# Half of the second layer norm's statistics taken off VectorE: a sum from the addition, squares on ScalarE, mean on GpSimd

## The chip, the cores and the metric

The program runs on all 8 NeuronCores of one Trainium2 chip, one launch, each core on its own inputs, with no traffic between them. The time is the device time of the slowest core in microseconds. Before the change three runs gave 623.22, 625.24 and 626.06 us (median 625.24).

## The reference, cut to what matters

Two blocks of a gated transformer work on 2048 tokens of 512 numbers (8 batches of 256). Every core computes the first mixing layer for all 2048 tokens, because the routing that follows chooses tokens over all of them; the later layers it computes for its own 256 tokens.

```python
def _layernorm(x, axis=-1, eps=1e-05):
    m = jnp.mean(x, axis=axis, keepdims=True)
    v = jnp.var(x, axis=axis, keepdims=True)
    return (x - m) / jnp.sqrt(v + eps)

x = x + tanh(g_xattn[0]) * conv_mixing(_layernorm(x), ctx)     # all 2048 tokens
x = x + tanh(g_ffn[0])   * expert_choice_ffn(_layernorm(x))    # <- the norm that the change touches
x = x + tanh(g_xattn[1]) * quantised_attention(_layernorm(x), ctx)
x = x + tanh(g_ffn[1])   * ternary_linear(x)
```

The norm in question is the second one. Its input x is the sum of the old x and the mixed rows; it needs a mean and a variance for each of the 2048 tokens, then a scaling, a transposition and the product with the router's weights.

## The kernel before, in words

Tokens lie in 16 tiles of 128 partitions by 512 numbers, all in the tile `sb_x`. Three programs follow one another: loading and transposing, the convolution (to about 295 us), and a long third one in which all else is interleaved. Each engine has its own written-out program, a loop over "beats" b = 0, 1, 2, ... The order on an engine is the order of the code in its loop; between engines only counting semaphores speak. An instruction that waits holds up all that is behind it on its engine.

The change lies in the first beats of the third program.

- **Beats 0 to 7 (the mixing, `MIX`)** take two tiles each, r = 2b and 2b+1. ScalarE copies the convolution's rows into a staging buffer (`stage_mixed`, L1341, two tiles ahead). TensorE turns them back into token order with four transposes (`back`, L956) into one of three PSUM banks. VectorE adds them to x (`add_mixed`, L1079) and takes the tile's statistics (`moments`, a bn_stats, L1085), one tile behind the addition.
- **Beside this, in every beat**, TensorE runs half of a value projection (`project`, four matmuls of 128x512 at L918), and from beat 2 on VectorE alternates between adding the bias to a projected tile of values (`take_values`, L1253) and keeping a running maximum of its magnitudes (`reach`, L1259), which ScalarE makes (`take_magnitudes`, L1350).
- **At the end of beat 5** VectorE turns the statistics of tiles 0 to 9 into mean and variance (`aggregate`: bn_aggr at L1091, plus epsilon at L1093), and GpSimd raises them to the power -1/2 (`deviations`, L848). At the end of beat 7 the same is done for tiles 10 to 15.
- **At the start of beat 7**, ahead of that beat's additions, VectorE normalises the first three tiles (`normalise`, L1104; the order is tiles 2 to 15, then 0 and 1, so the first eight that are normalised are all among tiles 0 to 9).
- **Beats 8 to 15 (the routing, `ROUTE`)**: TensorE transposes two normalised tiles (`norm_rows`, L969), projects values (L918) and computes the router's products (`logits`, L976), for which ScalarE first copies the transposed tile out of PSUM (`take_normed`, L1355). The transposes use the same three banks as the mixing, so `norm_rows(0)` and `norm_rows(1)` wait not only for their normalised tile but for the additions of tiles 13 and 14, which empty the banks.

GpSimd has little to do in these beats: at their start it splits the keys' bias into three bf16 parts (`split_bias`, five instructions, L857 to L865), then the two powers; from beat 16 on it places those parts for the key projection (`place_bias`, L871).

## Time and profile before

| quantity | value |
|---|---|
| median of three runs | 625.24 us (623.22 to 626.06) |
| the profiled execution | 627.58 us |
| its span, first to last instruction, slowest core (6) | 625.6 us (other cores 617.6 to 622.6) |
| TensorE busy | 558.9 us, 89% |
| VectorE busy | 533.0 us, 85% |
| ScalarE busy | 261.4 us, 42% |
| GpSimd busy | 259.2 us, 41% |
| mean granted clock of TensorE, core 6 | 0.973 of full speed |

All rows are of core 6 and of the profiled execution, with times from the start of its span. The busy shares are means over stages with different limits, so they say little on an edit that touches 25 us of 625. What counts is which engine the others wait for between 295 and 330 us, and which one after that.

### The profile page before, as it was taken

How to read it: one execution, taken by the hardware profiler on the slowest of the kernel's cores; microseconds unless marked ns; L12 is line 12 of the kernel's file. 1: busy time of each engine (PE TensorE's matmuls, PEld its weight loads, DVE VectorE, ACT ScalarE, POOL GpSimd, SP SyncE). 2: the span in 40 equal slices, each digit the busy share in tenths (PEclk: the TensorE clock that was granted, in tenths of full speed). 3: DMA queues.
4: the chain of work that ended last, by engine and by line, in shares of the span. 5: the costliest groups of instructions: out<-in, count | busy, mean ns of one | idle time of the engine just before them, and what ended most of it. 6: DMA issues, size and time to landing. Idle time of an engine off the chain costs nothing.

```text
span 625.6 us, 8640 instructions; the slowest of 8 cores (617.6 to 625.6 us)
## 1 busy us (share of the span) xinstructions
PE 558.9 (89%) x3297; PEld 379.9 (61%) x3297; DVE 533.0 (85%) x793; ACT 261.4 (42%) x292; POOL 259.2 (41%) x167
## 2 busy tenths in 40 slices
PE   1885799999999999997989998898999879888998
PEld 1552587787878878785657743344544445556665
DVE  2699599999998999998897349999889799899993
ACT  2655222232222222320423211114555658898981
POOL 1378986765676656730220100017667720300300
PEclk9999799999999999999899999998999979998999
DMA  6946069999786877871300500000000100000000
GB/s 198 260 115 120 2 82 135 124 102 116 109 100 120 80 109 89 102 82 21 80 1 2 186 0 1 1 0 2 0 1 1 48 20 2 2 3 1 1 19 18
DMA packets 24098, 38.37 MB, mean 61 GB/s; under 512 B 3605, under 2 KB 8469, under 8 KB 24058
## 3 DMA queue, kind: packets, MB, share of 16 engines
q1 hardware_dynamic: 24058, 37.83, 36.9%
q8 instruction: 26, 0.43, 0.3%
q14 instruction: 14, 0.11, 0.1%
HBM read 37.14 MB, written 0.69 MB: 60 GB/s over the span
## 4 chain that ended last, share of the span: by engine, by line
PE 27%; DVE 20%; issue 4%; ACT 1%; POOL 0%; DVEq 0%; ACTq 0%
PE psum L918 9%; DVE sb_work L1745 6%; PE psum L1594 2%; PE psum L1559 2%; PE psum L976 2%; PE psum L1548 2%; PE psum L945 2%; DVE sb_choice L1134 2%; PE psum L998 1%; DVE sb_x L1079 1%; PE psum L969 1%; DVE sb_stats L1085 1%; PE psum L1577 1%; DVE sb_work L1134 1%; DVE sb_v_top L1259 1%
## 5 line engine op out<-in xcount | busy, mean ns | idle before, releaser
L582 POOL TENSOR_TENSOR sb_region_c<-sb_region_a,sb_region_b 128x2048 f32<-128x2048 f32 x31 | 116.2, 3751 | 53.9 <-DVE sb_kv_low L639 53.3
L622 PE MATMUL psum<-sb_kv_high,sb_windows_high 128*128 128x512 f32 x320 | 125.9, 394 | 10.3 <-PEq L293 5.4
L918 PE MATMUL psum<-sb_region_d,sb_region_b 128*128 128x512 f32 x256 | 126.4, 619 | 3.3 <-DVE sb_work L1225 3.3
L571 ACT CAST sb_kv_high<-sb_region_c 128x2048 fp32r<-128x2048 f32 x31 | 59.1, 1908 | 162.7 <-PE psum L622 151.8
L622 PE MATMUL psum<-sb_kv_low,sb_windows_high 128*128 128x512 f32 x320 | 125.2, 391 | 0.0
L622 PE MATMUL psum<-sb_kv_high,sb_windows_low 128*128 128x512 f32 x320 | 125.0, 391 | 0.0
L1745 DVE TENSOR_SCALAR_CACHE_REDUCE sb_work<-psum,sb_small 128x1024 f32<-128x1024 f32 x64 | 79.7, 1276 | 1.9 <-PE psum L1548 1.4
L639 DVE TENSOR_TENSOR sb_kv_low<-sb_region_c,sb_kv_high 128x1792 fp32r<-128x1792 f32 x31 | 74.5, 2402 | 7.2 <-ACT sb_kv_high L571 7.2
L664 DVE TENSOR_TENSOR sb_region_c<-psum,sb_turned_ctx 128x2048 f32<-128x2048 f32 x31 | 71.0, 2291 | 7.5 <-PE psum L622 5.2
L622 PEld LDWEIGHTS psum<-sb_kv_high,sb_windows_high 128*128 128x128 f32 x320 | 60.4, 189 | 26.2 <-issue 13.8
L669 DVE TENSOR_REDUCE sb_region_a<-sb_region_c 128x256 f32<-128x2048 f32 x31 | 70.5, 2274 | 0.0
L918 PEld LDWEIGHTS psum<-sb_region_d,sb_region_b 128*128 128x128 f32 x256 | 45.2, 195 | 41.1 <-issue 37.3
L622 PEld LDWEIGHTS psum<-sb_kv_high,sb_windows_low 128*128 128x128 f32 x320 | 60.5, 189 | 12.7
L622 PEld LDWEIGHTS psum<-sb_kv_low,sb_windows_high 128*128 128x128 f32 x320 | 60.5, 189 | 12.4
L2044 ACT ACTIVATE sb_region_b<-sb_work,sb_small 128x2048 int16<-128x2048 f32 x32 | 64.1, 2005 | 8.2 <-DVE sb_small L1760 8.0
L879 POOL TENSOR_TENSOR sb_work<-sb_work 128x512 f32<-128x512 f32 x8 | 9.3, 1163 | 81.9 <-ACT sb_work L1364 81.9
L1559 PEld LDWEIGHTS psum<-sb_ident,sb_region_b 128*128 128x128 f16 x512 | 30.6, 99 | 17.1 <-issue 12.8
L1559 PE MATMUL psum<-sb_ident,sb_region_b 128*128 128x128 f16 x512 | 34.5, 221 | 3.7 <-ACT sb_region_b L2053 3.1
L589 POOL TENSOR_TENSOR sb_kv_low<-sb_region_c,sb_kv_high 128x256 fp32r<-128x256 f32 x31 | 26.4, 853 | 19.5 <-ACT sb_kv_high L571 19.5
L1350 ACT ACTIVATE sb_keys<-sb_region_c 128x512 f32<-128x512 f32 x16 | 10.1, 631 | 51.3 <-DVE sb_region_c L1253 51.3
L420 POOL TENSOR_TENSOR sb_x<-sb_x,sb_region_c 128x512 f32<-128x512 f32 x16 | 24.7, 1564 | 11.4 <-DVE sb_region_c L365 11.4
L2053 ACT COPY sb_region_b<-psum 128x1024 int32<-128x1024 int32 (+1 forms) x32 | 25.2, 789 | 4.0 <-PE psum L1559 4.0
(248 smaller groups left out, 826.6 us busy)
## 6 DMA issues: line engine op xcount, KB each, us to landing
sb_windows_high<-k_parts SPq DMA_DIRECT2D x32, 256.0 KB, 6.2
sb_windows_low<-k_parts SPq DMA_DIRECT2D x32, 256.0 KB, 8.0
sb_x<-x SPq DMA_DIRECT2D x4, 1024.0 KB, 12.9
sb_region_c<-ctx SPq DMA_DIRECT2D x16, 256.0 KB, 7.5
sb_turned_ctx<-ctx_turned SPq DMA_DIRECT2D x32, 128.0 KB, 3.4
sb_region_d<-L_xattn_Wkv SPq DMA_DIRECT2D x4, 512.0 KB, 4.2
sb_keys<-L_ffn_weight SPq DMA_DIRECT2D x1, 1024.0 KB, 8.6
sb_x<-L_ffn_expert_w SPq DMA_DIRECT2D x1, 1024.0 KB
```

Source lines behind the costliest of these rows:

```text
L571: nc.scalar.copy(m.kv_high[:, u, :], m.kv[:, u, :]).then_inc(kv_high, 1)
L582: nc.gpsimd.tensor_tensor(four(m.kv[:, g % 2, :]), v[:, :, g, :].unsqueeze(2).to_broadcast(shape), c[:, :, g, :].unsqueeze(3).to_broadcast ...
L589: nc.gpsimd.tensor_tensor(m.kv_low[:, u, chunk], m.kv[:, u, chunk], m.kv_high[:, u, chunk].bitcast(F32), ALU.subtract).then_inc(kv_low_las ...
L622: last = nc.tensor.matmul(m.psum[:, NC * u + lc, :], weights, rows[:, u, chunk], start=(mc == 0 and n == 0), stop=(mc == lc and n == len(p ...
L639: nc.vector.tensor_tensor(m.kv_low[:, u, chunk], m.kv[:, u, chunk], m.kv_high[:, u, chunk].bitcast(F32), ALU.subtract).then_inc(kv_low, 1)
L664: nc.vector.tensor_tensor(four(m.z), four(y), turned(g).unsqueeze(2).to_broadcast([P, CB, GW, GW]), ALU.mult).then_inc(gated, 1)
L669: nc.vector.tensor_reduce(out[:, :, g, :], four(m.z), AX.X, ALU.add).then_inc(mixed, 1)
L918: last = nc.tensor.matmul(out[:, u, :], cT[:, c, t, :], m.w_kv[:, c, column:column + D], start=(c == 0), stop=(c == NC - 1 and n < NT))
L1559: last = nc.tensor.transpose(T[i][:, j * P:(j + 1) * P], m.n_int[:, h % 2, i * half + j * P:i * half + (j + 1) * P].bitcast(FP16), m.ident ...
L1745: nc.vector.tensor_scalar(m.s_drained[:, h % 2, u * half:(u + 1) * half], S[u], m.q_scale[:, h:h + 1], None, ALU.mult, ALU.min, accum_out= ...
L2044: nc.scalar.activation(m.n_int[:, h % 2, :], m.s_drained[:, h % 2, :], ACT.Exp, bias=m.bias[:, h % 2:h % 2 + 1], scale=-1.0, accum_out=m.s ...
L2053: nc.scalar.copy(m.pT_words[:, h % 2, 0:banks, :], ps[:, 4:4 + banks, :].bitcast(I32)).then_inc(pT_first, 1)
```

## The change

Of the 16 tiles the even ones keep bn_stats and bn_aggr on VectorE. For the odd ones:

- the addition `add_mixed` itself also writes the sum of each row (`accum_out`) into `stats[:, r, 0]`;
- GpSimd makes minus the mean and the mean out of it, two instructions on 128x1 (`mean`), once the addition has signalled;
- ScalarE squares the tile with minus the mean as bias and sums (`squares`, 128x512, into a spare piece of `keys`);
- VectorE scales the sums of squares of all odd tiles of a group by 1/512 into the variances, inside `aggregate`, after a wait for ScalarE's semaphore `squares_done`.

The even tiles' bn_stats now follow the odd tile's addition, once a beat. GpSimd's `split_bias` moves from the start of the third program to beat 10. GpSimd's `mean` of a beat stands ahead of everything else that it does in that beat.

```diff
--- before.py
+++ after.py
@@ -220,6 +220,7 @@
 
     m.k_bias_given, m.k_bias_rest = keys[0:3, 1536:2048], keys[0:3, 6144:6656]
     m.k_bias_parts = [keys[0:3, at:at + 256].bitcast(BF16) for at in (6656, 6912, 7168)]
+    m.squares = keys[:, 7424:7936]
     m.raw, m.quant = (keys[:, at:at + NC * D].rearrange("p (c n) -> p c n", c=NC) for at in (2048, 4096))
     m.keysT = [t.bitcast(BF16).rearrange("p (t h k) -> p t h k", t=NT // 2, h=HEADS)[0:3 * HD] for t in (keys[:], m.region_a[:])]
 
@@ -725,6 +726,8 @@
     k_high = sem("k_high")
     k_rest = sem("k_rest")
     keysT_done = sem("keysT_done")
+    means_ready = sem("mixed_means_ready")
+    squares_done = sem("mixed_squares_done")
     magnitudes_ready = sem("magnitudes_ready")
     keysT_taken = sem("keysT_taken")
     last_step = sem("last_keys_step")
@@ -872,6 +875,12 @@
                 pool.wait_ge(step, 8 - n)
             nc.gpsimd.memset(ones, 1.0).then_inc(step, 1)
 
+        def mean(r):
+
+            pool.wait_ge(mix_added, r + 1)
+            nc.gpsimd.tensor_scalar(m.stats[:, r, 1:2], m.stats[:, r, 0:1], -1.0 / D, None, ALU.mult).then_inc(means_ready, 1)
+            nc.gpsimd.tensor_scalar(m.mean_var[:, r, 0:1], m.stats[:, r, 0:1], 1.0 / D, None, ALU.mult).then_inc(means_ready, 1)
+
         def split(t):
             k, parts = by_head(m.k_work[t % K_BUFFERS]), m.k_parts[:, t % 2]
 
@@ -886,12 +895,15 @@
             pool.wait_ge(k_high, 2 * t + 2)
             nc.gpsimd.tensor_tensor(parts[:, :, 2, :], k, parts[:, :, 1, :], ALU.subtract).then_inc(k_rest, 1)
 
-        split_bias(m.k_bias_given, m.k_bias_rest, m.k_bias_parts, k_bias_loaded, k_bias_step)
         for b in range(END):
+            if b in MIX:
+                mean(PER * b + 1)
             if b == MIX.stop - 2:
-                deviations(slice(0, EARLY), 2 * EARLY + 2)
+                deviations(slice(0, EARLY), EARLY + 3)
             if b == MIX.stop - 1:
-                deviations(slice(EARLY, NT), 2 * NT + 2)
+                deviations(slice(EARLY, NT), NT + 4)
+            if b == ROUTE.start + 2:
+                split_bias(m.k_bias_given, m.k_bias_rest, m.k_bias_parts, k_bias_loaded, k_bias_step)
             if b == SOFTMAX:
                 pool.wait_ge(normed, NT - NQ)
                 place_bias(m.keys_bias, m.keys_ones, m.k_bias_parts, k_bias_step)
@@ -1077,7 +1089,7 @@
 
             dve.wait_ge(mixT_back, r + 1)
             nc.vector.scalar_tensor_tensor(m.x[:, r, :], TURNED[r % TURNS], m.gates[:, 0:1], m.x[:, r, :],
-                                           ALU.mult, ALU.add).then_inc(mix_added, 1)
+                                           ALU.mult, ALU.add, accum_out=m.stats[:, r, 0:1] if r % 2 else None).then_inc(mix_added, 1)
 
         def moments(r):
 
@@ -1086,10 +1098,13 @@
 
         def aggregate(tiles, counted):
 
-            dve.wait_ge(norm_stats, tiles.stop + counted)
-            for r in tiles:
+            by_squares = slice(tiles.start + 1, tiles.stop, 2)
+            dve.wait_ge(norm_stats, tiles.stop // 2 + counted)
+            for r in tiles[::2]:
                 nc.vector.bn_aggr(m.mean_var[:, r, :], m.stats[:, r, :]).then_inc(norm_stats, 1)
-            dve.wait_ge(norm_stats, tiles.stop + counted + len(tiles))
+            dve.wait_ge(squares_done, tiles.stop // 2)
+            nc.vector.tensor_scalar(m.mean_var[:, by_squares, 1], m.stats[:, by_squares, 2], 1.0 / D, None, ALU.mult).then_inc(norm_stats, 1)
+            dve.wait_ge(norm_stats, tiles.stop // 2 + counted + len(tiles) // 2 + 1)
             nc.vector.tensor_scalar(m.var_eps[:, tiles.start:tiles.stop], m.mean_var[:, tiles.start:tiles.stop, 1],
                                     LN_EPS, None, ALU.add).then_inc(norm_stats, 1)
 
@@ -1280,13 +1295,12 @@
             if b in MIX:
                 for r in range(PER * b, PER * (b + 1)):
                     add_mixed(r)
-                    if r:
+                    if r % 2:
                         moments(r - 1)
                 if b == MIX.stop - 3:
                     aggregate(range(0, EARLY), 1)
                 if b == MIX.stop - 1:
-                    moments(NT - 1)
-                    aggregate(range(EARLY, NT), EARLY + 1)
+                    aggregate(range(EARLY, NT), EARLY // 2 + 2)
             if b in ROUTE:
                 for i in range(PER * (b - ROUTE.start), PER * (b - ROUTE.start + 1)):
                     if i + 3 < NT:
@@ -1340,6 +1354,13 @@
                 act.wait_ge(mixT_back, r - 1)
             nc.scalar.copy(m.mix_stage[:, r % 2, :].rearrange("p (c k) -> p c k", c=NC), mixT[:, :, r, :]).then_inc(staged, 1)
 
+        def squares(r):
+
+            act.wait_ge(means_ready, r + 1)
+            if r > 1:
+                act.wait_ge(squares_done, r // 2)
+            nc.scalar.activation(m.squares, m.x[:, r, :], ACT.Square, bias=m.stats[:, r, 1:2], accum_out=m.stats[:, r, 2:3]).then_inc(squares_done, 1)
+
         def take_magnitudes(t):
 
             act.wait_ge(values_taken, t + 1)
@@ -1379,6 +1400,10 @@
             if b in MIX:
                 for r in range(PER * b + 2, min(PER * (b + 1) + 2, NT)):
                     stage_mixed(r)
+                if b:
+                    squares(PER * b - 1)
+                if b == MIX.stop - 1:
+                    squares(NT - 1)
             if b in ROUTE:
                 for i in range(PER * (b - ROUTE.start), PER * (b - ROUTE.start + 1)):
                     take_normed(i)
```

The order of instructions at three places, names as in the section on the kernel (line numbers of the change are 3 to 25 higher than before).

GpSimd at the start of the third program, before: the bias is split first (L857 to L865), then come constants (L2002), then the two powers (L848).

```order
L857 CAST sb_keys<-sb_keys 3x512 [waits keys_bias_loaded]
L859 TENSOR_TENSOR sb_keys<-sb_keys 3x512 [waits keys_bias_step]
L861 CAST sb_keys<-sb_keys 3x512 [waits keys_bias_step]
L863 TENSOR_TENSOR sb_keys<-sb_keys 3x512 [waits keys_bias_step]
L865 CAST sb_keys<-sb_keys 3x512 [waits keys_bias_step]
L2002 MEMSET sb_small 128x1 [waits keys_bias_step]
L2002 MEMSET sb_small 128x1 x3
L848 TENSOR_TENSOR sb_rstd<-sb_var_eps,sb_minus_half 128x10 [waits norm_stats]
L848 TENSOR_TENSOR sb_rstd<-sb_var_eps,sb_minus_half 128x6 [waits norm_stats]
L871 COPY sb_x<-sb_keys 3x512 [waits normed]
```

GpSimd in the change, from the mean of tile 13 on (L881, L882; the powers are L851, the bias's split L860 to L868, its placing L874):

```order
L881 TENSOR_SCALAR sb_stats<-sb_stats 128x1 [waits mix_added]
L882 TENSOR_SCALAR sb_mean_var<-sb_stats 128x1
L851 TENSOR_TENSOR sb_rstd<-sb_var_eps,sb_minus_half 128x10 [waits norm_stats]
L881 TENSOR_SCALAR sb_stats<-sb_stats 128x1 [waits mix_added]
L882 TENSOR_SCALAR sb_mean_var<-sb_stats 128x1
L851 TENSOR_TENSOR sb_rstd<-sb_var_eps,sb_minus_half 128x6 [waits norm_stats]
L860 CAST sb_keys<-sb_keys 3x512 [waits keys_bias_loaded]
L862 TENSOR_TENSOR sb_keys<-sb_keys 3x512 [waits keys_bias_step]
L864 CAST sb_keys<-sb_keys 3x512 [waits keys_bias_step]
L866 TENSOR_TENSOR sb_keys<-sb_keys 3x512 [waits keys_bias_step]
L868 CAST sb_keys<-sb_keys 3x512 [waits keys_bias_step]
```

Each beat now has a pair of means that waits for VectorE's addition of the odd tile. The pair of tile 13 stands ahead of the power of tiles 0 to 9, the pair of tile 15 behind it, and the split of the bias comes after the second power. A library instruction ("ISA"), which stood ahead of L2016 much later in the program, now stands ahead of the first pair.

VectorE in beats 6 and 7, before, from the addition of tile 12 on (L1253 is the values' bias, L1104 the normalisation):

```order
L1079 SCALAR_TENSOR_TENSOR sb_x<-psum,sb_gates,sb_x 128x512 [waits mixT_back]
L1085 BN_STATS sb_stats<-sb_x 128x6 [waits mix_added]
L1079 SCALAR_TENSOR_TENSOR sb_x<-psum,sb_gates,sb_x 128x512 [waits mixT_back]
L1085 BN_STATS sb_stats<-sb_x 128x6 [waits mix_added]
L1253 TENSOR_TENSOR sb_region_c<-psum,sb_keys 128x512 [waits values_done]
L1104 TENSOR_SCALAR sb_region_c<-sb_x,sb_mean_var,sb_rstd 128x512 [waits rstd1_ready] x3
L1079 SCALAR_TENSOR_TENSOR sb_x<-psum,sb_gates,sb_x 128x512 [waits mixT_back]
L1085 BN_STATS sb_stats<-sb_x 128x6 [waits mix_added]
L1079 SCALAR_TENSOR_TENSOR sb_x<-psum,sb_gates,sb_x 128x512 [waits mixT_back]
L1085 BN_STATS sb_stats<-sb_x 128x6 [waits mix_added] x2
L1091 BN_AGGR sb_mean_var<-sb_stats 128x2 [waits norm_stats]
```

VectorE in beats 6 and 7 in the change (additions L1091, bn_stats L1097, normalisation L1119, bn_aggr L1104, variances of odd tiles L1106):

```order
L1091 SCALAR_TENSOR_TENSOR sb_x<-psum,sb_gates,sb_x 128x512 [waits mixT_back]
L1091 SCALAR_TENSOR_TENSOR sb_x,sb_stats<-psum,sb_gates,sb_x 128x512 [waits mixT_back]
L1097 BN_STATS sb_stats<-sb_x 128x6 [waits mix_added]
L1268 TENSOR_TENSOR sb_region_c<-psum,sb_keys 128x512 [waits values_done]
L1119 TENSOR_SCALAR sb_region_c<-sb_x,sb_mean_var,sb_rstd 128x512 [waits rstd1_ready] x3
L1091 SCALAR_TENSOR_TENSOR sb_x<-psum,sb_gates,sb_x 128x512 [waits mixT_back]
L1091 SCALAR_TENSOR_TENSOR sb_x,sb_stats<-psum,sb_gates,sb_x 128x512 [waits mixT_back]
L1097 BN_STATS sb_stats<-sb_x 128x6 [waits mix_added]
L1104 BN_AGGR sb_mean_var<-sb_stats 128x2 [waits norm_stats]
L1104 BN_AGGR sb_mean_var<-sb_stats 128x2 x2
L1106 TENSOR_SCALAR sb_mean_var<-sb_stats 128x3 [waits mixed_squares_done]
L1108 TENSOR_SCALAR sb_var_eps<-sb_mean_var 128x6 [waits norm_stats]
```

Every second bn_stats is gone, and the variances of the odd tiles add one instruction that waits for ScalarE's `mixed_squares_done`; the normalisation keeps its place and its wait.

ScalarE in beats 4 to 8, before (copies of mixed rows L1341, magnitudes L1350, copies of transposed tiles L1355):

```order
L1341 COPY sb_region_c<-sb_region_a 128x512 [waits mixT_back] x4
L1350 ACTIVATE sb_keys<-sb_region_c 128x512 [waits values_taken]
L1341 COPY sb_region_c<-sb_region_a 128x512 [waits mixT_back] x4
L1350 ACTIVATE sb_keys<-sb_region_c 128x512 [waits v_step,values_taken]
L1355 COPY sb_region_c<-psum 128x512 [waits normT_done] x2
```

ScalarE in the change from beat 4's magnitudes on (copies of mixed rows L1355, squares L1362, magnitudes L1371, copies of transposed tiles L1376):

```order
L1371 ACTIVATE sb_keys<-sb_region_c 128x512 [waits values_taken]
L1355 COPY sb_region_c<-sb_region_a 128x512 [waits mixT_back] x2
L1362 ACTIVATE sb_keys,sb_stats<-sb_x,sb_stats 128x512 [waits mixed_squares_done,mixed_means_ready]
L1355 COPY sb_region_c<-sb_region_a 128x512 [waits mixT_back] x2
L1362 ACTIVATE sb_keys,sb_stats<-sb_x,sb_stats 128x512 [waits mixed_squares_done,mixed_means_ready]
L1371 ACTIVATE sb_keys<-sb_region_c 128x512 [waits v_step,values_taken]
L1362 ACTIVATE sb_keys,sb_stats<-sb_x,sb_stats 128x512 [waits mixed_squares_done,mixed_means_ready] x2
L1376 COPY sb_region_c<-psum 128x512 [waits normT_done] x2
```

One square stands behind the copies of each beat from beat 1 on, and the squares of tiles 13 and 15 stand ahead of the first copy of a transposed tile.

## Rows read from the trace of the kernel before

**Rows 1.** Chain that ended last, by time: start us, us, what.

```profile
302.07 0.75 DVE sb_x L1079
...
323.46 0.63 PE psum L969 x4
...
371.19 0.18 DVE sb_reached L1141 x2
```

**Rows 2.** Timeline of TensorE, beats 1 to 8: start us, us, instruction [idle before <-releaser].

```profile
301.43 1.04 PE L956 MATMUL psum<-sb_ternary,sb_region_c 128*128 128x128 f32 x8
302.30 1.88 PE L918 MATMUL psum<-sb_region_d,sb_region_b 128*128 128x512 f32 x4
304.02 1.04 PE L956 MATMUL psum<-sb_ternary,sb_region_c 128*128 128x128 f32 x8
...
315.28 1.18 PE L956 MATMUL psum<-sb_ternary,sb_region_c 128*128 128x128 f32 x8 [0.72 <-ACT sb_region_c L1341]
...
318.99 0.63 PE L956 MATMUL psum<-sb_ternary,sb_region_c 128*128 128x128 f32 x4 [0.38 <-DVE sb_x L1079]
...
321.80 0.66 PE L969 MATMUL psum<-sb_ident,sb_region_c 128*128 128x128 f32 x4 [0.46 <-DVE sb_region_c L1104]
323.46 0.63 PE L969 MATMUL psum<-sb_ident,sb_region_c 128*128 128x128 f32 x4 [1.01 <-DVE sb_x L1079]
```

**Rows 3.** Timeline of VectorE, beats 5 to 7.

```profile
316.60 0.78 DVE L1091 BATCH_NORM_AGGREGATE sb_mean_var<-sb_stats 128x2 f32<-128x6 f32 x10
...
318.10 0.74 DVE L1079 SCALAR_TENSOR_TENSOR sb_x<-psum,sb_gates,sb_x 128x512 f32<-128x512 f32 x1
318.76 0.68 DVE L1085 BATCH_NORM_STATS2 sb_stats<-sb_x 128x6 f32<-128x512 f32 x1
319.36 0.74 DVE L1079 SCALAR_TENSOR_TENSOR sb_x<-psum,sb_gates,sb_x 128x512 f32<-128x512 f32 x1
...
320.61 0.68 DVE L1253 TENSOR_TENSOR sb_region_c<-psum,sb_keys 128x512 f32<-128x512 f32 x1
321.20 1.46 DVE L1104 TENSOR_SCALAR sb_region_c<-sb_x,sb_mean_var,sb_rstd 128x512 f32<-128x512 f32 x3
322.57 0.75 DVE L1079 SCALAR_TENSOR_TENSOR sb_x<-psum,sb_gates,sb_x 128x512 f32<-128x512 f32 x1
```

**Rows 4.** Timeline of GpSimd, the first power.

```profile
317.67 2.34 POOL L848 TENSOR_TENSOR sb_rstd<-sb_var_eps,sb_minus_half 128x10 f32<-128x10 f32 x1 [13.04 <-DVE sb_var_eps L1093]
```

**Rows 5.** Timeline of three engines in the last layer's norm.

```profile
584.76 0.75 DVE L1857 SCALAR_TENSOR_TENSOR sb_region_d<-psum,sb_gates,sb_x 128x512 f32<-128x512 f32 x1
...
585.60 0.19 POOL L1952 TENSOR_TENSOR sb_small<-sb_small 128x1 f32<-128x1 f32 x1 [41.46 <-DVE sb_region_d L1857]
...
586.21 0.73 ACT L2090 ACTIVATE sb_region_d<-sb_region_d,sb_small 128x512 f32<-128x512 f32 x1
...
586.93 1.99 ACT L2044 ACTIVATE sb_region_b<-sb_work,sb_small 128x2048 int16<-128x2048 f32 x1
...
587.11 0.19 POOL L1956 TENSOR_TENSOR sb_small<-sb_small 128x1 f32<-128x1 f32 x1 [1.32 <-ACT sb_region_d L2090]
...
587.38 0.19 POOL L1958 TENSOR_TENSOR sb_small<-sb_small 128x1 f32<-128x1 f32 x1
```

**Rows 6.** Timeline of ScalarE, the first copy of a transposed tile.

```profile
322.49 0.58 ACT L1355 COPY sb_region_c<-psum 128x512 f32<-128x512 f32 x1 [0.54 <-PE psum L969]
```

**Rows 7.** Line L2016: duration ns min/median/max, first and last start us; POOLq is GpSimd's sequencer.

```profile
L2016 POOL TENSOR_SCALAR sb_region_b<-sb_region_b,sb_v_scale x4: 691/692/695, 503.4 to 505.4; 128x512 f32<-128x512 f32 x4
L2016 POOLq MODIFY_POOL_CONFIG  x2: 9/9/9, 499.9 to 500.0; - x2
```

**Rows 8.** Timeline of TensorE, a longer wait in the key stage.

```profile
434.57 3.59 PE L918 MATMUL psum<-sb_region_d,sb_region_b 128*128 128x512 f32 x4 [2.05 <-DVE sb_work L1225]
```

**Rows 9.** TensorE in windows: us, busy (x), granted clock, DMA share, GB/s.

```profile
434.00:436.00 2.00, 1.43 (x2) 0.61 0.00 0
```

**Rows 10.** The same windows view in beat 8.

```profile
322.00:324.00 2.00, 0.99 (x9) 1.00 0.00 0
```

## The prediction

> **What bounds the kernel now.** I read the chain that ended last first, in order of time, then the timelines of the engines from 294 to 346 us, then the end of the kernel, where the same three operations already occur together. The chain [rows 1] runs on VectorE, save for gaps of under half a microsecond, from the addition at 302.07 (tile 2, beat 1) to that of tile 14; from 323.46 to 371.19 it is TensorE's alone (48 us of transposes, projections, logits and experts), and then VectorE's search begins. So time saved on VectorE in the mixing is worth something only as far as it lets TensorE's transposes at 323.46 start earlier. How far can it? TensorE's idle in the stretch is 0.72 + 0.38 + 0.46 + 1.01 = 2.57 us [rows 2]. With all of it gone the kernel is 2.57 us faster, 0.4%. That is the ceiling of this edit, whatever VectorE saves.
>
> Time of one beat, start to start. TensorE: transposes 302.30 - 301.43 = 0.87, projection 304.02 - 302.30 = 1.72, together 2.59 [rows 2]. VectorE [rows 3]: addition 0.66 (318.10 to 318.76), bn_stats 0.60 (to 319.36), values' bias 0.59 (320.61 to 321.20), and the running maximum in every other beat alike; so 2 x 1.26 + 0.59 = 3.11 before, half a microsecond over TensorE's 2.59.
>
> **The change part by part.** *Removed from VectorE:* 8 bn_stats, 8 x 0.60 = 4.8 us, and 8 bn_aggr at 0.78/10 = 0.08. A beat comes to 2.51, now under TensorE's 2.59. *The sum in the addition:* at the kernel's end the same addition with a sum takes 0.75, as without [rows 3, 5]; it costs nothing on VectorE, and GpSimd takes up its result 0.84 after its start (584.76 to 585.60).
>
> *Beats 2 to 7 on TensorE* then need 6 x 2.59 = 15.54 from 304.02 and end at 319.56. Before, the first transposes of beat 8 stood at 321.80, of that 0.46 idle. So the mixing itself ends about 1.8 us sooner. Not all of it arrives.
>
> *A new wait at the start of beat 7.* The power for tiles 0 to 9 used to start at 317.67 and take 2.34 [rows 4]; it was over before VectorE came to normalise at 321.20. Now GpSimd first does the pair of means of tile 13, which wait for VectorE's addition of tile 13, two additions later than the statistics themselves. In time:
> - Tile 10's transposes start at 304.02 + 3 x 2.59 = 311.79; VectorE follows 0.64 later (301.43 to 302.07, rows 1, 2): additions at 312.43 and 313.09, bn_stats 313.75, five bn_aggr to 314.75.
> - ScalarE in that beat: magnitudes after beat 4's values (311.76 + 0.68), so 312.5 to 313.1; two copies at 0.58 [rows 6] to 314.24; the square of tile 9, seen by a waiting engine 0.90 after its start (586.21 to 587.11, rows 5): 315.14. VectorE waits 0.4 for it.
> - Two small operations (0.2) and the running maximum (0.6) bring VectorE to 315.94; additions of tiles 12 and 13 at 315.94 and 316.60; bn_stats and values' bias end at 318.45.
> - GpSimd: 316.60 + 0.84 = 317.44, two means. The trace has no multiplication by a constant on 128x1 there. Bounds: nothing at all, or 0.69 each, as for 128x512 [rows 7]. Nearest is the 128x1 product of two inputs, 0.27 start to start with a wait [rows 5]; I take 0.54 for the two, the bounds move the result by -0.5 and +0.9 us. The power starts at 317.98, ends at 320.32; VectorE normalises from 320.4, after 1.95 us of idling.
>
> *What TensorE gets.* Normalised tile to transposes 0.60 (321.20 to 321.80): 321.0, so TensorE idles 1.44 from 319.56. The second pair of transposes waits for tile 14's addition: 320.4 + 1.37 = 321.77 (321.20 to 322.57, rows 3), and 0.89 more (322.57 to 323.46): 322.66. That is 0.80 ahead of before.
>
> *A second wait, in beat 8.* ScalarE's copies of the transposed tiles now stand behind the square of tile 15: addition 321.77 + 0.66 = 322.43, GpSimd 323.27, means to 323.81, square 0.72 of ScalarE (586.21 to 586.93, rows 5) to 324.53, copy to 325.1. The logits would else start after transposes and projection at 322.66 + 0.47 + 1.72 = 324.85; they start at 325.17. This gives back 0.32. VectorE waits there for the same square (0.5 us or so) before normalising tile 5, which TensorE wants only after both logits of the beat.
>
> *The split of the bias* (five GpSimd instructions) moves past both powers. It is wanted in beat 16; ahead of it in the queue GpSimd waits for nothing that comes late. Beside it VectorE may run slower; in the routing VectorE has no piece in the chain between 323.46 and 371.19 [rows 1], and that slack hides it. Without the cover each 0.1 on a normalisation would cost as much. No DMA is added, moved or passed. *The library instruction* moves from 499.9 to the start of the third program, about 295. At its old place the first multiplication came 3.4 us after it [rows 7], so 3.4 bounds it. Here ScalarE comes to the first square only at 303.2: its copies of tiles 4 and 5 start 0.64 after the transposes at 301.43 and take 2 x 0.58. Even 3.4 counted from the first mean's own turn, which comes after tile 1's addition, at most a beat ahead of tile 2's (302.07 - 2.59 = 299.5), is over by 302.9. So I cost it at nothing, with a bound of 0 to +0.6 (rival 2).
>
> Sum: -0.80 + 0.32 = -0.48, about 0.5 us. From the profiled execution's 627.58 that makes 627.1; that execution was 2.3 above the median 625.24, so the median of runs becomes 624.7.
>
> The Trainium skill, GPSIMD Engine Reference, section 2.1 (Instruction dispatch), says that the first call to a freshly loaded library pays about 6 us more, with no instruction in the profile to show it. The 3.4 of rows 7 contain that first call at a normal 0.69, so the trace sets less. By the rule, counted from a first call near 299.5, the first means would be ready near 305.8 and the sum would be about nil in place of -0.5.
>
> **The rivals.**
> 1. *All of TensorE's idle goes*: -2.57, 622.7 us. For it: VectorE's beat is now shorter than TensorE's. Against it: the power. It would have to be over by 318.9, 0.9 after its start, and it took 2.34 [rows 4].
> 2. *The first mean comes late, nothing is gained.* ScalarE sits at the square of tile 1 from 303.2, and the copies of tiles 6 and 7, which TensorE needs at 304.02 + 2.59 = 306.61, are behind it. 306.61 less a copy (0.6) and a square (0.8) is 305.2; a mean that is ready later than that moves TensorE by as much. At 305.8 it costs 0.6: 625.3 us, and the change does not do what it says. For it: GpSimd does nothing like this on 128x1 in the whole trace. Against it: the 3.4 of rows 7, by which it would be ready 2.5 us earlier.
> 3. *The clock falls: slower.* TensorE's idle ahead of beat 8 becomes about as long as the one at 434.57: after 2.05 us four matmuls took 3.59 instead of 1.88, at a granted clock of 0.61 in that window, near the lower of the two levels, 1.2 GHz [rows 2, 8, 9]. The waits of 0.46 and 1.01 before left it at 1.00, 2.4 GHz [rows 10]. My idle of 1.44 lies between. The rival decides if normalisation comes 0.6 later than I reckon, that is if the two means take 1.15 instead of 0.54. Price 1.71 + 0.6 - 0.5 = +1.8: 627.0 us; with means at their upper bound +2.2, and a low clock for some 2 us longer adds 1: 628.4.
>
> **How the numbers follow.** Forecast 60%; rival 1 13%; rival 2 12%; rival 3 15%. The likeliest gives 624.7, with its own range 623.9 to 625.6 from the bounds on the means. Range to cover 8 in 10: down to rival 1 (622.7, less 0.4 for the spread of a median, whose three runs lay 2.8 apart) and up to 627.9 in rival 3. About 0.5%, 3.1 us, is what a measurement of this kernel can tell from no change. Faster by more would need 622.1, below the ceiling of 2.57: 7%, for runs that fall low. Slower by more would need 628.4, the far end of rival 3: 9%. Same: 84%.
>
> **What would show it.** In the changed profile: additions of tiles 4, 6, 8, 10 wait for TensorE's transposes; TensorE has no idle between 304 and about 319.6; VectorE idles 1.5 to 2.5 us before the three normalisations, released by GpSimd's power, and before each variance of odd tiles, released by ScalarE; ScalarE's first copy of a transposed tile comes right behind a square; TensorE's clock stays at 1.00 through beat 8, and it is without idle from the first logits to the search. Wrong is the forecast if the power ends before VectorE's values' bias, if the clock falls, or if the transposes at 323.46 move by more than 2 us either way.

## The result, and the profile of the changed kernel

The changed kernel takes 621.7 us (median of 17 runs, 619.81 to 624.62); before, measured with it, took 624.56 (16 runs). The ratio is 0.9959, 95% interval 0.9947 to 0.9971. It is 2.86 us faster by the medians, 1.8 to 3.3 by the interval; the forecast was half a microsecond, and the median lies below the stated range. A few runs, one of before (663.43 us) and some in the experiments, are over 1% longer than the rest and are left out of all medians and ratios here.

The profiled run took 619.81 us, its slowest core (2) 618.0. The page's first part, busy time and share by engine:

```profile
span 618.0 us, 8674 instructions; the slowest of 8 cores (614.6 to 618.0 us)
PE 556.3 (90%) x3297; PEld 380.7 (62%) x3297; DVE 528.9 (86%) x787; ACT 267.0 (43%) x308; POOL 261.8 (42%) x183
```

VectorE is busy 4.1 us less than before, ScalarE 5.6 more. TensorE is busy 2.6 us less although it issues the same 3297 matmuls: part of the gain is in how long matmuls take.

The third program begins between 286 and 297 us, differently from core to core and run to run, with or without the change. So all comparisons below go by stages within a core. Three marks on TensorE: the transposes of beat 2, those of beat 9, and the first sum of the search. In us:

| kernel | beat 2 to beat 9 | beat 9 to search | cores with half clock in the first expert |
|---|---|---|---|
| before | 23.32 on all cores | 43.52 on six, 41.82 on two | 6 of 8 |
| changed | 22.06 on all cores | 41.82 on all | 0 of 8 |

So there are two gains. The mixing gives **1.26** (forecast: 0.48). The routing with the first experts, whose length I had taken as fixed, gives **1.70** on most cores.

*The mixing.* TensorE's timeline after (start us, us, instruction, idle before and its releaser), to be held against [rows 2]:

```profile
299.46 1.04 PE L968 MATMUL psum<-sb_ternary,sb_region_c 128*128 128x128 f32 x8
...
313.30 1.88 PE L930 MATMUL psum<-sb_region_d,sb_region_b 128*128 128x512 f32 x4
315.69 0.66 PE L981 MATMUL psum<-sb_ident,sb_region_c 128*128 128x128 f32 x4 [0.51 <-DVE sb_region_c L1119]
317.35 0.63 PE L981 MATMUL psum<-sb_ident,sb_region_c 128*128 128x128 f32 x4 [1.01 <-DVE sb_x L1091]
...
319.72 1.96 PE L988 MATMUL psum<-sb_router_w,sb_region_c 128*128 128x16 f32 x16
321.53 1.07 PE L981 MATMUL psum<-sb_ident,sb_region_c 128*128 128x128 f32 x8
```

From 299.46 to the end of beat 7's projection (313.30 + 1.72 = 315.02) there is no idle: 15.56 us, forecast 15.54. The waits of 0.72 and 0.38 are gone, and the first routing transposes wait 0.51, where the forecast had 1.44. What they wait for, on VectorE and GpSimd:

```profile
310.34 0.17 DVE L1106 TENSOR_SCALAR sb_mean_var<-sb_stats 128x5 f32<-128x5 f32 x1
...
311.24 1.40 DVE L1091 SCALAR_TENSOR_TENSOR sb_x<-psum,sb_gates,sb_x 128x512 f32<-128x512 f32 x2
...
315.08 1.46 DVE L1119 TENSOR_SCALAR sb_region_c<-sb_x,sb_mean_var,sb_rstd 128x512 f32<-128x512 f32 x3 [1.24 <-POOL sb_rstd L851]
...
319.23 0.17 DVE L1106 TENSOR_SCALAR sb_mean_var<-sb_stats 128x3 f32<-128x3 f32 x1 [0.41 <-ACT sb_keys L1362]
```

```profile
294.32 0.24 POOL L881 TENSOR_SCALAR sb_stats<-sb_stats 128x1 f32<-128x1 f32 x1 [18.07 <-DVE sb_x L1091]
...
312.73 0.21 POOL L881 TENSOR_SCALAR sb_stats<-sb_stats 128x1 f32<-128x1 f32 x1 [2.97 <-DVE sb_x L1091]
312.90 0.21 POOL L882 TENSOR_SCALAR sb_mean_var<-sb_stats 128x1 f32<-128x1 f32 x1
313.07 1.98 POOL L851 TENSOR_TENSOR sb_rstd<-sb_var_eps,sb_minus_half 128x10 f32<-128x10 f32 x1
```

The forecast's new wait is there: the normalisation at 315.08 is released by the power, and the power stands directly behind the mean of tile 13. The chain of waits shows it as a link, where before it had none on GpSimd (start us, us, what):

```profile
312.73 0.21 POOL sb_stats L881
312.94 0.17 POOL sb_mean_var L882
313.11 1.95 POOL sb_rstd L851
```

*The experts.* Before, core 6: TensorE's timeline and then its clock in windows (us, busy, granted clock, DMA share, GB/s).

```profile
356.18 1.85 PE L976 MATMUL psum<-sb_router_w,sb_x 128*128 128x16 f32 x16
357.96 1.12 PE L996 MATMUL psum<-sb_region_a,sb_ones 1*128 1x512 f32 x2
359.02 5.40 PE L998 MATMUL psum<-sb_x 128*128 128x512 f32 x8
```

```profile
358.00:359.00 1.00, 1.00 (x3) 1.00 0.00 0
359.00:360.00 1.00, 1.00 (x3) 0.67 0.00 0
360.00:361.00 1.00, 1.00 (x2) 0.50 0.00 0
...
362.00:363.00 1.00, 1.00 (x3) 0.62 0.00 0
363.00:364.00 1.00, 1.00 (x4) 1.00 0.00 0
```

After, core 2, the same instructions:

```profile
350.36 1.85 PE L988 MATMUL psum<-sb_router_w,sb_x 128*128 128x16 f32 x16
352.14 1.12 PE L1008 MATMUL psum<-sb_region_a,sb_ones 1*128 1x512 f32 x2
353.19 3.70 PE L1010 MATMUL psum<-sb_x 128*128 128x512 f32 x8
```

Eight equal products take 5.40 us before and 3.70 after: 1.70. In between the granted clock falls to 0.50, the 1.2 GHz level, for 3.4 us, while TensorE is busy without a break; what came before is the last router products (128x16) and the bias products, which use one row. On two of before's eight cores (0 and 7) it does not happen, and there L998 takes 3.70 as after.

### The profile page after: what moved, and what is told of

Same layout as the page of the kernel before. It is cut to its first block, busy times and chain, and to the rows that moved or that the text cites. A ratio compares the mean times of both kernels' runs of the same rounds, so it can differ in the third digit from the quotient of the medians.

```text
span 618.0 us, 8674 instructions; the slowest of 8 cores (614.6 to 618.0 us)
## 1 busy us (share of the span) xinstructions
PE 556.3 (90%) x3297; PEld 380.7 (62%) x3297; DVE 528.9 (86%) x787; ACT 267.0 (43%) x308; POOL 261.8 (42%) x183
## 4 chain that ended last, share of the span: by engine, by line
PE 27%; DVE 19%; issue 4%; ACT 1%; POOL 1%; DVEq 0%; ACTq 0%
PE psum L930 10%; DVE sb_work L1770 6%; PE psum L1619 2%; PE psum L988 2%; PE psum L1584 2%; PE psum L1573 2%; PE psum L957 2%; DVE sb_choice L1149 2%; PE psum L1010 1%; PE psum L981 1%; DVE sb_x L1091 1%; PE psum L1602 1%; DVE sb_work L1149 1%; DVE sb_v_top L1274 1%; DVE sb_region_c L1268 1%
## 5 line engine op out<-in xcount | busy, mean ns | idle before, releaser
L640 DVE TENSOR_TENSOR sb_kv_low<-sb_region_c,sb_kv_high 128x1792 fp32r<-128x1792 f32 x31 | 73.0, 2354 | 7.2 <-ACT sb_kv_high L572 7.2
L1371 ACT ACTIVATE sb_keys<-sb_region_c 128x512 f32<-128x512 f32 x16 | 10.1, 631 | 42.6 <-DVE sb_region_c L1268 42.6
```

Of the source, the lines that this page charges most:

```text
L640: nc.vector.tensor_tensor(m.kv_low[:, u, chunk], m.kv[:, u, chunk], m.kv_high[:, u, chunk].bitcast(F32), ALU.subtract).then_inc(kv_low, 1)
```

## The experiments

The study had three questions. Does the change itself cure the fall of the clock, or only its timing? What made the mixing's gain larger than forecast? And do the parts of the change that I cost at nothing cost nothing? Medians and ratios are against before in the same batch: 624.66 us (20 runs) for the delay, the power and the early split; 625.26 (16 runs) for the others.

A number used below: how far behind the *rise* of the clock, from 0.50 to 1.00 at the start of the third program, the first expert's bias products begin. On core 6 of before, in windows as above:

```profile
300.00:301.00 1.00, 1.00 (x3) 0.50 0.73 111
301.00:302.00 1.00, 1.00 (x7) 0.84 0.82 268
302.00:303.00 1.00, 1.00 (x7) 1.00 1.00 379
```

The middle window's 0.84 puts the rise at 301.3, and the bias products at 357.96 begin 56.65 us behind it. The number is 57.42 and 57.72 us on the two cores of before that keep the clock and 56.15 to 56.65 on the six that lose it; after the change it is 54.88 to 55.55.

**Before, once more.** The kernel before, unchanged.

> The kernel before, unchanged, for a second profile of 8 cores. In the first one six of the eight cores took 43.5 us from the transposes of beat 9 to the first sum of the search, two took 41.8; in the six the granted clock fell to half for 3.5 us in the first expert's products, each time 57.9 us after it had risen at the start of the third program. Theory P (the place of that stretch behind the clock's rise decides): again most cores at 43.5, each of them with its experts 56.1 to 56.7 us behind the rise, and beat 2 to beat 9 at 23.32 us in all. Rival Q (something that happened in that one execution): all or nearly all at 41.8.

627.6 us. Beat 2 to beat 9 23.32 on all cores. The clock falls on seven of eight, whose bias products begin 56.06 to 57.35 us behind the rise; on core 2, at 57.71, it doesn't. Theory P's picture, not Q's, though over a wider stretch than the 56.1 to 56.7 expected. Same kernel, other cores: whether a core loses the clock follows its timing, not its number.

**A delay added to the change.** In beat 12 TensorE repeats 1.3 us of products whose result nobody uses, so that the experts stand about where they stood before.

```diff
@@ TensorE, after the transposes of a routing beat
+            if b == 12:
+                nc.tensor.matmul(ps[:, 1, 0:512], cT[:, 0, 0, :], m.w_kv[:, 0, 0:512], start=True, stop=True)
+                nc.tensor.matmul(ps[:, 1, 0:256], cT[:, 0, 0, :], m.w_kv[:, 0, 0:256], start=True, stop=True)
```

> The changed kernel with 1.29 us of additional products on TensorE in beat 12 (a 128x512 and a 128x256 product of the values' operands into a bank that nothing reads), all else as it is. It puts the experts back to where they were before, 56.2 to 56.8 us behind the clock's rise. Theory P: the low clock returns in most cores, beat 9 to the search takes 41.8 + 1.3 + 1.7 = 44.8 us in them, and the kernel is at 0.998 to 1.001 of the kernel before, so that what the change gave has gone twice over. Rival Q (the change itself, by the moved split of the bias or the emptier engines, keeps the clock up): 43.1 us in all cores, and 0.997 to 0.998.

624.65 us (8 runs), ratio 1.0002 (0.9979 to 1.0026). The mixing keeps its gain (22.06), but beat 9 to the search now takes 44.76 to 44.81 on seven cores and 43.11 on core 1: the delay itself (1.29), and the fall, which is back (44.81 - 43.11 = 1.70). Bias products 56.12 to 57.26 us behind the rise on the seven, 57.77 on core 1. On core 5:

```profile
353.76 1.12 PE L1008 MATMUL psum<-sb_region_a,sb_ones 1*128 1x512 f32 x2
354.81 5.40 PE L1010 MATMUL psum<-sb_x 128*128 128x512 f32 x8
```

These are theory P's numbers, not Q's. So nothing that the change does keeps the clock up; it moved the stretch to a place where it stays up, and a delay of 1.3 us moves it back.

**The power first.** GpSimd raises the variances of tiles 0 to 9 ahead of the mean of tile 13.

```diff
@@ GpSimd, third program
         for b in range(END):
-            if b in MIX:
-                mean(PER * b + 1)
             if b == MIX.stop - 2:
                 deviations(slice(0, EARLY), EARLY + 3)
+            if b in MIX:
+                mean(PER * b + 1)
```

> The changed kernel with the power of tiles 0 to 9 ahead of the mean of tile 13 in GpSimd's order. VectorE should not wait any more before normalising in beat 7 (1.24 us before), and TensorE's 0.51 us of idle ahead of beat 8 should go, with the second pair of transposes some 1.2 us earlier at most; beat 2 to beat 9 falls from 22.06 to 21.0 to 21.5 us, since the square of tile 15 then decides over the logits. On the power of 128x10 (2.34 before, 1.98 in the changed kernel): here it starts again beside the running maximum, as before. If VectorE's maximum with its two inputs from SBUF slows it (theory S), it takes about 2.3; if the library loaded ahead of it makes it faster (theory L), about 2.0. Clock in the experts: by theory P no fall (54.0 to 55.0 us behind the rise). Time 0.993 to 0.996.

620.24 us (9 runs), ratio 0.9935 (0.9912 to 0.9958). Beat 2 to beat 9: 20.71 on all cores, below the expected range. The power and TensorE on core 2:

```profile
314.06 2.35 POOL L851 TENSOR_TENSOR sb_rstd<-sb_var_eps,sb_minus_half 128x10 f32<-128x10 f32 x1 [1.05 <-DVE sb_var_eps L1108]
```

```profile
318.28 0.60 PE L981 MATMUL psum<-sb_ident,sb_region_c 128*128 128x128 f32 x4
319.27 0.63 PE L981 MATMUL psum<-sb_ident,sb_region_c 128*128 128x128 f32 x4 [0.40 <-DVE sb_x L1091]
```

The power takes 2.35 again, as in [rows 4], and ends before anyone wants it; the first wait is gone altogether and the second falls from 1.01 to 0.40. So the forecast named the right wait. The length of the power followed theory S: back to 2.35 beside VectorE's running maximum; theory L fell. On the clock I was wrong: it fell on four cores (2, 4, 5, 6: bias products 53.60 to 53.81 us behind the rise) and stayed up on four (54.10 to 55.15), where I had expected no fall.

**The split early.** The change with `split_bias` back at the start of the third program, ahead of the first mean.

```diff
@@ GpSimd, third program
+        split_bias(m.k_bias_given, m.k_bias_rest, m.k_bias_parts, k_bias_loaded, k_bias_step)
         for b in range(END):
...
-            if b == ROUTE.start + 2:
-                split_bias(m.k_bias_given, m.k_bias_rest, m.k_bias_parts, k_bias_loaded, k_bias_step)
```

> The changed kernel with the split of the keys' bias back at the start of GpSimd's program, ahead of the first mean. Before the change it ran from 300.0 to 304.4, 3.6 to 8.0 us after the first transposes; so the first mean would be ready some 8.5 us after them, the square of tile 1 at 9.3, and the copies of tiles 6 and 7 at 9.9 and 10.4, where TensorE wants them at 10.2 and 10.7. Theory M (the move mattered little): beat 2 to beat 9 within 0.2 of 22.06 us. Rival (the late first means hold ScalarE and through it TensorE): 22.5 us or more.

624.87 us, one run. Beat 2 to beat 9 is 22.05 to 22.12 on six cores, but 22.38 on core 4 and 23.09 on core 7. On core 7, GpSimd and then TensorE:

```profile
299.81 0.60 POOL L860 CAST sb_keys<-sb_keys 3x512 bf16<-3x512 f32 x1 [20.00 <-DMA sb_keys<-L_xattn_bkv]
...
304.29 0.24 POOL L881 TENSOR_SCALAR sb_stats<-sb_stats 128x1 f32<-128x1 f32 x1
```

```profile
306.12 1.18 PE L967 MATMUL psum<-sb_ternary,sb_region_c 128*128 128x128 f32 x8 [0.73 <-ACT sb_region_c L1354]
```

Theory M on six cores, its rival on core 7, and core 4 between the two. The split waits for a DMA that lands latest on this core (it starts 4.76 us behind the first transposes, 2.07 to 4.59 on the others), the first mean waits behind the split, ScalarE's square behind the mean, the copies of the next rows behind the square, and TensorE behind those: the path of the forecast's rival 2, released by a DMA in place of a library. In this one run, moving the split is a safeguard worth nothing on most cores, 0.3 us on one and 1 us on another. On the clock: cores 0, 1 and 7 lost it (56.10 to 56.50), the others (54.93 to 55.65) kept it.

**The split alone.** Before, with only `split_bias` moved to beat 10 (the same two hunks, the other way round).

> The kernel before, with the bias split alone moved from the start of the third program to beat 10. Theory: the split has no part in the gain of 2.9 us. From the transposes of beat 2 to those of beat 9 it takes 23.32 us, as before, on all cores, and from there to the first sum of the search 43.5 us in most cores (with the low clock in the first expert's products) and 41.8 in the few that it leaves out; the time is that of before, within 0.3%. Rival: GpSimd's five early instructions hold something up in beats 0 to 2, and moving them is worth some of the gain: then 23.32 falls, or the time from the start of the third program to beat 2 does.

626.61 us, one run. The mixing stays at 23.32; the clock falls on all eight cores (56.34 to 57.11), and beat 9 to the search takes 43.68 to 43.73, that is 0.2 more than before. On core 2, VectorE beside the split, and TensorE two beats on:

```profile
327.34 1.90 DVE L1105 TENSOR_SCALAR sb_region_c<-sb_x,sb_mean_var,sb_rstd 128x512 f32<-128x512 f32 x2
```

```profile
331.49 0.38 PE L1005 MATMUL psum<-sb_tmp,sb_ones 128*128 128x1 f32 x2
331.73 1.96 PE L919 MATMUL psum<-sb_region_d,sb_region_b 128*128 128x512 f32 x4
```

The pair of normalisations takes 1.90 beside GpSimd's work, 0.99 before (two at 328.54 on core 6). The reduction behind it (128x2048) is late, and so is TensorE's small sum of its result at 331.49: from that beat's transposes to its projection it takes 1.26 (330.47 to 331.73), before 1.05 (331.68 to 332.73). In the changed kernel the pair is as slow (1.93), but VectorE comes to it earlier, and beat 9 to the search has the same 41.82 as before's undisturbed cores. Moving the split, by itself, brings none of the gain.

**The projection ahead of the experts, alone.** Before, with TensorE's half projection of beat 16 moved ahead of the first expert. Four 128x512 products now stand between the last router products and the bias products.

```diff
@@ TensorE, beat 16 (SOFTMAX)
+            if b == SOFTMAX:
+                project(b // 2, b % 2)
...
-            if b < BEATS:
+            if b < BEATS and b != SOFTMAX:
```

> The kernel before, with one thing changed: in beat 16 TensorE does its half projection (four products of 128x512) ahead of the first expert instead of behind it, so that the short products of the logits and the one-row products of the expert's bias no longer follow one another directly. Theory A (the clock falls because of that run of short products): no low clock in any core, beat 2 to beat 9 still 23.32 us, beat 9 to the search 41.8 on all cores in place of 43.5 on most; ratio 0.997 (0.996 to 0.998). Rival B (the place behind the rise of the clock decides, whatever TensorE does there): the clock falls about 57.9 us behind the rise all the same, in most cores, now in the projection; beat 9 to the search stays at 43.5 there, ratio 1.000.

623.24 us (12 runs), ratio 0.9968 (0.9942 to 0.9994). Beat 2 to beat 9 23.32, beat 9 to the search 41.91 to 41.92, and no low clock between 330 and 380 us, on any core. Theory A's numbers to 0.1 us, and the unforeseen gain without any of the change. Counted by the bias products it is a weaker test than I had thought: they now begin 57.94 to 59.54 us behind the rise, past the 57.42 from which before, too, had kept the clock. The next run closes that gap.

**The power first and the projection first.** Both edits together on the change.

> The change, with the power for tiles 0 to 9 ahead of the mean of tile 13, and in beat 16 the half projection ahead of the first expert. Theory A (the run of short products lets the clock fall): no low clock in any core, beat 2 to beat 9 20.71 us and beat 9 to the search 41.8 on all cores; ratio 0.993 (0.991 to 0.994). Rival B (only the place behind the rise decides): the expert's bias products come 1.72 us later than with the power alone moved, at 55.3 to 57.4 us behind the rise, where before and with the delay nearly every core fell; so low clock in at least half of the cores, 43.5 us from beat 9 to the search there, and a ratio of 0.9955 or more.

619.79 us (6 runs), ratio 0.9905 (0.9877 to 0.9932), a little below the expected range. Its median is the lowest of all, and it is better than the change by intervals that don't touch; those of the power alone and of the last experiment overlap with it. Beat 2 to beat 9 20.71 and beat 9 to the search 41.91 to 41.92 on all cores. No core loses the clock, with the bias products 55.79 to 56.92 us behind the rise, a stretch in which every core of the other kernels from 56.06 on had lost it. Core 3, two routing beats and the first expert:

```profile
321.94 1.07 PE L981 MATMUL psum<-sb_ident,sb_region_c 128*128 128x128 f32 x8
...
326.27 1.07 PE L981 MATMUL psum<-sb_ident,sb_region_c 128*128 128x128 f32 x8
...
350.77 1.85 PE L988 MATMUL psum<-sb_router_w,sb_x 128*128 128x16 f32 x16
352.48 1.96 PE L930 MATMUL psum<-sb_region_d,sb_region_b 128*128 128x512 f32 x4
354.37 1.12 PE L1008 MATMUL psum<-sb_region_a,sb_ones 1*128 1x512 f32 x2
355.42 3.70 PE L1010 MATMUL psum<-sb_x 128*128 128x512 f32 x8
```

```profile
355.00:356.00 1.00, 1.00 (x4) 1.00 0.00 0
356.00:357.00 1.00, 1.00 (x4) 1.00 0.00 0
```

The moved projection pushes the bias products back but not the last router products, so the place has to be counted by these too. With nothing between the two, the clock fell on every core whose last router products began 54.28 to 55.56 us behind the rise, and stayed up at 52.31 to 53.86. In this run they begin at 52.19 to 53.33, which counted that way is no test; in the run with the projection alone they begin in the losing stretch on seven of eight cores (54.35 to 55.56), and none lost the clock.

Rival B fell, by the two runs together: the place alone does not lower the clock. It takes the place and the run of short products that were there. Which of the two kinds of short products counts, or whether both do, was not separated.

**The last odd tiles by bn_stats again.** As the kernel before this, but tiles 13 and 15 leave the squares.

```diff
@@ VectorE, mixing
+    SQUARED = range(1, 13, 2)
...
+                        if r not in SQUARED:
+                            moments(r)
```

> As the kernel with the power and the projection moved, and the last two odd tiles (13 and 15) take their statistics by bn_stats on VectorE again, so that ScalarE squares only tiles 1 to 11. Theory: in beat 8 the copies of the transposed tiles no longer stand behind the square of tile 15, which gives back some 0.3 us, while VectorE has two bn_stats more in beats 6 and 7 (2 x 0.60), of which at most 0.6 comes on the path through the addition of tile 14: beat 2 to beat 9 20.4 to 20.9 us, ratio 0.992 to 0.994. Rival: the two bn_stats delay the second transposes of beat 8 by their full length, and 20.71 becomes 21.3 or more, ratio 0.995. As for the clock, both theories as for the kernel with the power and the projection moved.

621.07 us (6 runs), ratio 0.9926 (0.9899 to 0.9954). Beat 2 to beat 9 21.02 on all cores, between the two expectations and 0.31 more than without this edit. Core 0, TensorE:

```profile
321.04 0.63 PE L982 MATMUL psum<-sb_ident,sb_region_c 128*128 128x128 f32 x4 [0.98 <-DVE sb_x L1094]
...
323.23 1.85 PE L989 MATMUL psum<-sb_router_w,sb_region_c 128*128 128x16 f32 x16
324.93 1.07 PE L982 MATMUL psum<-sb_ident,sb_region_c 128*128 128x128 f32 x8
```

The wait of the router products did go: from the projection (321.51) to the next transposes is now 3.42, against 3.69 with the squares. But tile 13's bn_stats brings the second transposes 0.58 later, counted from beat 2. By these stage times the squares of the last tiles pay, in spite of the wait they bring; the intervals of the two ratios overlap.

## Why the prediction was wrong, step by step

Two things failed: a term of the mixing's sum, which was to give 0.80 and gave 1.55, and the step that took all behind it as of fixed length, where 1.70 came from.

**Right: the mechanism of the mixing.** VectorE's beat fell under TensorE's; TensorE ran without idle to the end of beat 7; a new wait on the power behind the mean of tile 13 took back part of the gain; a second one, router products behind the square of tile 15, took back 0.29 (forecast 0.32: 0.19 in their start, 0.10 in their length). The sum in the addition was free: two additions take 1.40, and the read of the accumulator lies beside the next instruction. GpSimd begins the mean 0.83 after the addition of tile 13 starts (forecast 0.84).

**Mis-sized: the wait at beat 7.** The second transposes were to come 0.80 earlier and came 1.55 earlier. Counted from beat 2, the normalisation started at 15.62 instead of 16.38, of that:
- *"VectorE waits 0.4 for it"* (the square of tile 9): no wait [L1106 at 310.34]. ScalarE reached the square 0.18 earlier than worked out and VectorE its variance 0.15 later. Worth 0.14 at the next addition.
- *"I take 0.54 for the two"* (means): 0.34, from 312.73 to 313.07. Worth 0.20. My bounds were 0 and 1.38, and I took the two-input operation, dearer than the thing itself.
- *"The power ... 2.34"* [rows 4]: 1.98. Worth 0.36. The duration of before was taken over although the edit moved what lay beside it. In before and with the power first it runs beside VectorE's running maximum of two SBUF operands (313.89 in the latter) and takes 2.34 and 2.35; in the change it comes after that and takes 1.98. The Trainium skill, GPSIMD Engine Reference, section 1 (Specifications), lists contention with VectorE's instructions of two SBUF inputs; the runs fit it, with 0.37 us on a 128x10 power. That it is the maximum was not separated: two additions and a bn_stats also run beside the slow power, while beside the fast one VectorE does the values' bias and then waits.

Together 0.70 of the 0.76; the rest lies in the hand-over from the power to VectorE.

**Wrong: the ceiling.** *"With all of it gone the kernel is 2.57 us faster. That is the ceiling of this edit"* failed twice. First, the idle figures in the brackets are less than what a wait costs. They count from the end that the profile shows for the projection, 1.88 behind its start, though without a wait the next instruction starts 1.72 behind it; and the transposes behind a wait take longer, 1.01 from 315.28 in place of 0.87. Start to start, six mixing beats at 2.59 and one routing beat at 4.33 (321.94 to 326.27 in the fastest kernel) make 19.87; before took 23.32, so 3.45 was to be had, not 2.57. The best version got 2.61 of it. Second, and this was the larger error: the stretch from 323.46 to 371.19 [rows 1] was taken as of fixed length because TensorE is never idle there. It was not at its full clock. One line of windows over that stretch would have shown 0.50 at 360 us; I looked at the clock only where I expected a wait [rows 9, 10]. None of the three signs of being wrong at the prediction's end came: they look at the mixing, and at a clock that the change would lower, not at one that was low before it.

**The rivals.** Rival 1 (all idle goes) had a time, 622.7, nearer to the result than the forecast had, but by luck: TensorE still waits 0.51 and 1.01. Rival 2 (first mean late) did not happen: the first mean, at 294.32, took 0.24, with the library instruction 3.6 us ahead of it. With the split early that instruction stands 0.14 us ahead of the first mean on all cores, and the mean again takes 0.24. So neither price of the prediction was paid, not the 3.4 of the rows and not the 6 us of the Trainium skill, GPSIMD Engine Reference, section 2.1 (Instruction dispatch). Rival 3 had the sign reversed. The clock did decide the size of the result, and not through an idle of TensorE: it already fell in the kernel before, and the change moved the stretch out of the fall.

**The remainder.** 1.26 + 1.70 = 2.96 on six of eight cores is about the measured 2.86. It is not a full account of the slowest core, whose identity and start vary. In the key stage a second fall, the 3.59 of [rows 8] behind a wait of 2.05, occurs on 8, 7 and 5 cores in the two profiles of before and that of the split alone, on 4 in the changed kernel, on 8 in the last experiment. In those five profiles it takes 97.6 to 97.7 us from the first sum of the search to the transposes of the rounded queries (L1667 in before) on cores without the fall, and 99.2 to 99.4 with it. The wait is there without the fall too (2.07 on core 1 of the changed kernel, where the four products behind it take 1.98). So this fall may have a part in the difference as well; it was not studied, and what decides it stays open.

## What to carry to other kernels

Before a stretch of full TensorE work is called fixed, read the granted clock through all of it, on every core: a shift of 1.26 us upstream was worth 1.7 us there, and a delay of 1.3 us took it back. A gain of that sort belongs to the timing and not to the edit. Here it held on all 24 cores seen once the run of short products was broken up, which an independent projection, moved, did for 0.1 us. And when an instruction moves, its duration is to be taken from a place where the same instructions run beside it on the other engines, not from its old place.

## What the runs showed of the hardware that was not expected

- The clock of a TensorE that is never idle fell to 1.2 GHz for 3.4 us, behind 16 products of 128x16 and two of one row. The Trainium skill, TensorE: Matmul & The Clock Gate, section "HAM oscillation — how this bites in real kernels", tells of falls behind waits; here no wait stands before it.
- Over 56 core traces in which router and bias products follow one another, the fall began either 58.0 us behind the rise (bias products at 56.06 to 57.35) or 54.6 behind it (53.60 to 53.81), and did not come where they began at 54.10 to 55.65 or at 57.42 to 57.77. With a projection between them it came on none of 24 cores, at 55.6 to 59.5.
- On one core of before (bias products at 57.35) the low level lasted 6.8 us instead of 3.4, and beat 9 to the search took 45.17.
- Two normalisations on VectorE take 1.90 to 1.93 beside GpSimd's split of 3x512, and 0.99 without.
